# A quantized cross attention on one fixed timetable of units, with norms, routing and ranks in set places between them

### Which function is being tuned?

```python
x = x + _L1_attn_ref(_layernorm(x), ...)
x = x + _L1_xattn_ref(_layernorm(x), ctx_2048, ...)      # the stage that changes
x = x + _L1_ffn_ref(_layernorm(x), ...)                  # 16 experts, top 4 of a router
# _L1_xattn_ref
q = (x @ Wq + bq).reshape(1, B * N, H, hd)
kv = (cond @ Wkv + bkv).reshape(1, -1, 2, H, hd)
...
q = _fq_sym(q, axis=-1)          # scale by the largest of 16, round, clip to +-127
k = _fq_sym(k, axis=-1)
v = _fq_sym(v, axis=2)
attn = jnp.einsum('bhqd,bhkd->bhqk', q, k)
attn = jax.nn.softmax(attn.astype(jnp.float32), axis=-1)
attn = _fq_unsigned(attn, axis=-1)   # 0..255 of the row's largest
out = jnp.einsum('bhqk,bhkd->bhqd', attn, v)
return out @ Wp + bp
```

### What was edited?

The walk with its list of generators goes. Every engine now has a written-out loop over the same rounds (16 per tile, with three tiles' worth of rounds after the last), and each piece of the work beside the units has a fixed round `h` within a tile. The queries, the selection and the ranks remain generators on VectorE, one step per round. Nothing is run to its end at a tile's first head. The last step of the queries (`c1_Q3`, the clip that writes three copies) moves from VectorE to GpSimd. The exponentials have 5 buffers for 4, the rounded units 5 for 3, the turned pairs 3 for 2; the transposition stands 6 rounds behind the score for 5, the product with the values 9 for 8. The norm helpers are split by tile, and the selection and rank helpers (`dve_rank_a`, `dve_rank_b`) get `yield`s; the first layer runs these through at once as before.

```diff
-                self.ee = [wk(512) for _ in range(4)]
-                self.ei = [wk(256, BF) for _ in range(3)]
-                self.aT = [wk(512, BF) for _ in range(2)]
+                self.ee = [wk(512) for _ in range(5)]
+                self.ei = [wk(256, BF) for _ in range(5)]
+                self.aT = [wk(512, BF) for _ in range(3)]
...
-            def walk(self, q, begin, each, done):
...
+            def ln4(self, t):
+                p = (t + 3) // 2
+                return p if t % 2 and 2 <= p < B else None
+            def ln5(self, t):
+                p = (t - 3) // 2
+                return p if t % 2 and 0 <= p < B - 1 else None
...
             def tensor(self, q):
+                self.pe_q(q, 0)
+                self.pe_qt(q, 0)
+                for i, (t, h) in enumerate(self.rounds):
+                    if i < self.N:
+                        self.pe_scores(q, t, h)
+                    if 9 <= i < self.N + 9:
+                        u, g = self.unit(i - 9)
+                        if g == 3:
+                            self.pe_pv(q, u, 0)
+                        if g % 2 and g > 1:
+                            self.pe_pv(q, u, g // 2)
+                    if 6 <= i < self.N + 6:
+                        self.pe_turn(q, *self.unit(i - 6))
+                    if h == 0 and 2 <= t < T + 2:
+                        self.pe_o(q, t - 2)
+                    if h == 2 and t + 1 < T:
+                        self.pe_q(q, t + 1)
+                    if h == 5 and self.ln4(t - 1):
+                        ln_turn(q, 4, self.ln4(t - 1), self.r1)
+                    if h == 8 and self.ln5(t) is not None:
+                        ln_turn(q, 5, self.ln5(t), self.r1)
+                    if h == 8 and self.ln5(t - 1) is not None:
+                        experts[1].pe_rank(q, self.ln5(t - 1), self.r1)
+                    if h == 11 and t + 1 < T:
+                        self.pe_qt(q, t + 1)
+                    if h == 12 and 1 <= t < T + 1:
+                        self.pe_ot(q, t - 1)
+                    if h == 15 and self.ln5(t) is not None:
+                        router_mms(q, 1, self.ln5(t), self.r1)
...
             def vector(self, q):
...
+                for i, (t, h) in enumerate(self.rounds):
+                    if 1 <= i < self.N + 1:
+                        self.dve_max(q, *self.unit(i - 1))
+                    if 3 <= i < self.N + 3:
+                        self.dve_round(q, *self.unit(i - 3))
...
+                    if h == 3 and t + 1 < T:
+                        queries.append(self.dve_queries(q, t + 1))
+                    steps(queries)
...
+                    if h == 9 and 1 <= t < T + 1:
+                        self.dve_on(q, t - 1)
...
+                    if h in (10, 11) and self.ln4(t):
+                        ln_stat(q, 4, 2 * self.ln4(t) + h - 10)
+                    if h in (14, 15) and self.ln4(t):
+                        ln_norm1(q, 4, 2 * self.ln4(t) + h - 14)
+                    if h in (2, 3) and self.ln5(t) is not None:
+                        ln_stat(q, 5, 2 * self.ln5(t) + h - 2)
+                    if h in (4, 5) and self.ln5(t) is not None:
+                        ln_norm1(q, 5, 2 * self.ln5(t) + h - 4, ends(4))
+                    if h == 1 and self.ln5(t - 1) is not None:
+                        rank.append(experts[1].dve_rank_a(q, self.ln5(t - 1)))
+                    if h == 9 and self.ln5(t - 1) is not None:
+                        rank.append(experts[1].dve_rank_b(q, self.ln5(t - 1)))
+                    steps(rank)
...
             def gpsimd(self, q):
+                rows_out = []
+                self.pool_Q3(q, 0)
+                for i, (t, h) in enumerate(self.rounds):
+                    if 1 <= i < self.N + 1:
+                        self.pool_nb(q, *self.unit(i - 1))
+                    if h in (3, 4) and self.ln5(t) is not None:
+                        ln_pow1(q, 5, 2 * self.ln5(t) + h - 3)
+                    if h == 9 and t + 1 < T:
+                        self.pool_Q3(q, t + 1)
...
+                    if h == 13 and self.ln5(t - 1) is not None:
+                        rows_out.append(experts[1].pool_scatter(q, self.ln5(t - 1)))
+                    if h % 2 == 0:
+                        steps(rows_out)
```

More of the change, by code:

```diff
@@ L237, in decoder, with ln_stat, ln_pow1 @@
         ln_before = {}
+        def ln_stat(q, s, t):
+            e = q.e
+            q.wait_ge(*x_ready(s, t))
+            e.bn_stats(st[:, t, :], x[:, t, :]).then_inc(*q.step())
+            q.wait_ge(q.chain())
+            e.bn_aggr(mv[:, t, :], st[:, t, :]).then_inc(*q.step())
+            q.wait_ge(q.chain())
+            e.tensor_scalar(ve[:, t:t + 1], mv[:, t, 1:2], 1e-5, None, ALU.add).then_inc(*up("ve", s, t))
+        def ln_pow1(q, s, t):
+            q.wait_ge(at("consts", "half"), at("ve", s, t))
+            q.e.tensor_tensor(rstd[:, t:t + 1], ve[:, t:t + 1], half[:, :], ALU.pow).then_inc(*up("rstd", s, t))
@@ L239, in ln_stats, with ln_norm1 @@
+        def ln_norm1(q, s, t, base=()):
+            if s not in (2, 5):
+                before = ln_before.get((s, t // 2))
+                q.wait_ge(at("ln_t", *before) if before else None)
+            q.wait_ge(at("rstd", s, t), at("ve", s, t), *base)
+            q.e.tensor_scalar(normed(s, t), x[:, t, :], mv[:, t, 0:1], rstd[:, t:t + 1],
+                              ALU.subtract, ALU.mult).then_inc(*up("xn", s, t))
         def ln_stats(q, s, p):
-            e = q.e
             for t in (2 * p, 2 * p + 1):
[L242 to L247, removed]
+                ln_stat(q, s, t)
@@ L249, in ln_pow @@
         def ln_pow(q, s, p):
             for t in (2 * p, 2 * p + 1):
-                q.wait_ge(at("consts", "half"), at("ve", s, t))
-                q.e.tensor_tensor(rstd[:, t:t + 1], ve[:, t:t + 1], half[:, :], ALU.pow).then_inc(*up("rstd", s, t))
+                ln_pow1(q, s, t)
         def ln_norm(q, s, p, base=()):
             for t in (2 * p, 2 * p + 1):
-                if s not in (2, 5):
-                    before = ln_before.get((s, p))
-                    q.wait_ge(at("ln_t", *before) if before else None)
@@ L259, in ln_norm @@
[L259 to L261 removed]
+                ln_norm1(q, s, t, base)
         def ln_turn(q, s, p, ring):
@@ L942, in vector @@
                     if b > 1:
-                        experts[0].dve_rank_b(q, b - 2)
-                experts[0].dve_rank_a(q, B - 2)
-                experts[0].dve_rank_b(q, B - 2)
+                        steps([experts[0].dve_rank_b(q, b - 2)], 99)
+                steps([experts[0].dve_rank_a(q, B - 2)], 99)
+                steps([experts[0].dve_rank_b(q, B - 2)], 99)
             def scalar(self, q):
@@ L1177, in dve_rank_b @@
                     e.max(w8[:, t, :], Ia[:, t, :]).then_inc(*q.step())
+                yield
                 q.wait_ge(q.chain())
@@ L1547, in __init__ @@
             def __init__(self):
-                wk = Work(work, 0, 9700)
+                wk = Work(work, 0, 8460)
                 self.am, self.qf = wk(16), wk(256)
@@ L1554, in __init__ @@
                 self.se, self.rs = [wk(16) for _ in range(2)], wk(16)
-                self.ee = [wk(512) for _ in range(4)]
-                self.ei = [wk(256, BF) for _ in range(3)]
-                self.aT = [wk(512, BF) for _ in range(2)]
+                self.ee = [wk(512) for _ in range(5)]
+                self.ei = [wk(256, BF) for _ in range(5)]
+                self.aT = [wk(512, BF) for _ in range(3)]
                 self.On, self.OnT = wk(256), halves(wk(256))
                 self.r1, self.r2, self.r3, self.bO = (0, 1), (2, 3, 4), (5, 6), (7,)
-                self.units = [(t, h) for t in range(T) for h in range(H)]
+                self.N = H * T
@@ L1562, in unit @@
+                self.rounds = [divmod(i, H) for i in range(H * (T + 3))]
             def unit(self, n):
-                return self.units[n] if n >= 0 else (-1, -1)
-            def walk(self, q, begin, each, done):
[L1567 to L1596, removed]
@@ L1602, in pe_queries, with pe_qt @@
                 pair_mms(q, PS[bk][:, 0:256], [(xnt(t)[k], wq1[:, k, :]) for k in range(2)]).then_inc(*up("c1_q", t))
-                for _ in range(7):
-                    yield
+            def pe_qt(self, q, t):
                 bk, free = banks.take(self.r1, ("c1_qt", t), [("c1_q3", t)])
@@ L1696, in dve_queries, with dve_max @@
                 q.wait_ge(q.chain())
[L1697 to L1720, removed]
-            def dve_exp(self, q, t, h):
+                e.tensor_scalar(qf, qf, MAGIC, MAGIC, ALU.add, ALU.subtract).then_inc(*up("c1_qr", t))
+            def dve_max(self, q, t, h):
                 q.wait_ge(at("c1_s", t, h), at("c1_nb", t - 1, h), *ends(4))
@@ L1727, in dve_round @@
                 n = H * t + h
-                q.wait_ge(at("c1_exp", t, h), at("c1_at", *self.unit(n - 3)))
```

(133 more changed lines are left out.)

58 lines of the change are left out of this document (16 added, 42 removed).

### What does the profiler show before the change?

One profiled execution on the slowest core, in us unless ns is written; L12 is line 12 of the kernel. 1 busy time (PEld: TensorE's weight loads), 2 busy tenths in 40 slices (PEclk: granted clock), 3 DMA queues, 4 the chain that ended last, 5 costly groups with the idle time before them and its releaser, 6 DMA issues.

```text
span 1548.4 us, 25829 instructions
## 1 busy us (share of the span) xinstructions
PE 1205.2 (78%) x8255; PEld 828.6 (54%) x8255; DVE 900.9 (58%) x2538; ACT 676.9 (44%) x1412; POOL 416.5 (27%) x666
## 2 busy tenths in 40 slices
PE   5699989983999997588987657666766657999982
PEld 3467757761666664365654435444444334787641
DVE  4546654662332222567666889888988863644344
ACT  2335544321211111144444879777977962333100
POOL 1001101347000000415221335443543442000366
PEclk8899999995999999588999788878977968999997
DMA  8746644012111112534420100000000003454333
GB/s 171 145 115 141 148 98 164 28 46 83 38 45 48 45 45 92 119 92 108 121 66 28 84 4 25 29 15 14 29 29 10 19 28 106 147 158 151 113 111 110
DMA packets 83200, 122.60 MB, mean 79 GB/s; under 512 B 13638, under 2 KB 71110, under 8 KB 79567
## 3 DMA queue, kind: packets, MB, share of 16 engines
q1 hardware_dynamic: 73852, 95.78, 23.3%
q0 software_dynamic: 9216, 25.18, 5.4%
HBM read 76.73 MB, written 43.78 MB: 78 GB/s over the span
## 4 chain that ended last, share of the span: by engine, by line
PE 46%; issue 16%; ACT 13%; DVE 10%; DMA 7%; POOL 5%; SPq 2%; another core or an unknown queue 0%; POOLq 0%; ACTq 0%; DVEq 0%
PE ps L219 14%; PE ps L1061 13%; ACT work L1781 7%; PE ps L1078 6%; ACT work L1788 3%; DMA W<-q_parts 3%; PE ps L414 2%; POOL xs_scratch L1366 2%; PE ps L1046 2%; PE ps L1070 2%; PE ps L434 1%; POOL work L1817 1%; DVE work L550 1%; POOL rstd L252 1%; PE ps L449 1%
## 5 line engine op out<-in xcount | busy, mean ns | idle before, releaser
L1061 PE MATMUL ps<-W,work 128*128 x628 | 225.4, 492 | 3.6 <-issue 3.2
L1781 ACT ACTIVATE work<-ps,work 128x512 f32<-128x512 f32 x256 | 203.6, 810 | 28.5 <-POOL work L1817 28.3
L1280 DVE TENSOR_TENSOR work<-work,ps 128x128 f32<-128x128 f32 (+1 forms) x118 | 49.7, 421 | 239.7 <-ACT work L1346 239.7
L1630 PE MATMUL ps<-SM,work 128*128 128x512 bf16 x256 | 113.9, 447 | 89.7 <-ACT work L1781 85.4
L550 DVE TENSOR_REDUCE work<-ps 128x2 f32<-128x512 f32 (+1 forms) x192 | 128.2, 686 | 88.0 <-PE ps L417 86.2
L1724 DVE TENSOR_REDUCE work<-ps 128x1 f32<-128x512 f32 x256 | 174.2, 681 | 6.7 <-PE ps L1630 6.4
L653 ACT ACTIVATE work<-ps 128x512 f32<-128x512 f32 x192 | 112.9, 601 | 110.5 <-PE ps L437 105.5
L1061 PEld LDWEIGHTS ps<-W,work 128*128 128x128 f32 x628 | 111.0, 191 | 68.4 <-issue 63.9
L252 POOL TENSOR_TENSOR rstd<-ve,half 128x1 f32<-128x1 f32 x96 | 53.1, 557 | 335.7 <-DVE ve L247 335.4
L1817 POOL TENSOR_SCALAR work<-work 128x1 f32<-128x1 f32 x256 | 97.5, 381 | 166.6 <-DVE work L1724 160.3
L1788 ACT COPY work<-ps 128x1024 bf16<-128x1024 bf16 x128 | 132.1, 1034 | 0.4 <-PE ps L1640 0.4
(11 more groups left out here) (246 smaller groups left out, 2401.2 us busy)
## 6 DMA issues: line engine op xcount, KB each, us to landing
work<-xs_scratch SPq DMA_DIRECT2D x118, 128.0 KB, 2.0
ys_scratch<-work SPq DMA_DIRECT2D x118, 128.0 KB, 1.9
q_parts<-work SPq DMA_DIRECT2D x48, 128.0 KB
W<-k_parts SPq DMA_DIRECT2D x48, 128.0 KB
W<-q_parts SPq DMA_DIRECT2D x16, 384.0 KB
W<-in_w_in SPq DMA_DIRECT2D x6, 1024.0 KB, 11.3
W<-q_parts SPq DMA_DIRECT2D x16, 256.0 KB
W<-in_w_out SPq DMA_DIRECT2D x1, 4096.0 KB, 20.1
```

Source lines behind the costliest of these rows:

```text
L1061: mm = q.e.matmul(PS[bks[c]][:, 0:N], self.XT[s % 2][:, k, :], w[:, k, bass.ds(regs[s] + 512 * c if c else regs[s], N)], start=k == 0, sto ...
L1630: q.e.matmul(PS[bk][:, :], self.q3T[t % 2][:, h // 2, :], kM[:, h, :], start=True, stop=True).then_inc(*up("c1_s", t, h))
L1781: q.e.activation(self.ee[n % 4], PS[banks.of["c1_s", t, h]][:, :], ACT.Exp, bias=self.nb[:, h:h + 1], scale=self.sq[t % 2][:, h:h + 1], ac ...
```

### How fast was the old version?

| what | us |
|---|---|
| median of three runs | 1552.43 |
| the profiled execution | 1550.18 (its span 1548.4) |
| first and last score product of the stage (L1630) start at | 853.7 and 1258.0 |
| busy in the whole span: TensorE, VectorE, ScalarE, GpSimd | 1205.2, 900.9, 676.9, 416.5 |

### What did the forecast say?

It saw no single engine limiting throughout, but VectorE and ScalarE nearly full after the change: 42.8 us plus about 2.5 for waits, 45.3 for 52, saving 50 us over seven and a half pairs, less 5: 1507 us, range 1493 to 1529.

### What happened to the run time?

The edit saved 1.5% of the run time.

The changed kernel takes 1528.08 us (median of four runs, 1526.59 to 1531.18) against 1553.42 us: a ratio of 0.9846, with a 95% interval of 0.9817 to 0.9875, so about 1.5% faster. Forecast were 1507 us, or 45 us off; 25 us came.

A forecast was written before the change was run, and what follows sets the result against it.

The forecast's parts named there:

- two terms of the sum and its floor: Second cross attention, two stretches: VectorE 43.9 us less 1.1 is 42.8, ScalarE 41.7; with 2.5 for waits, 45.3 for 52.
- VectorE waits in its own queue, the units stand behind it, and fixed places remove that: Thin stretches of second cross attention: VectorE waits on router, selection and power; spread pieces should be ready when it arrives.
- One or two more buffers: Second cross attention: one more buffer for exponentials and turned units, two more for rounded ones; no separate saving given.
- Less 1.1 us per pair for the operation moved to GpSimd: Second cross attention: one 0.55 us VectorE operation per tile goes to GpSimd, cutting VectorE's 43.9 us to 42.8.
- 2.5 us per pair for mutual waits, over seven and a half pairs: Second cross attention: 2.5 us allowed for VectorE and ScalarE waits; 6.7 us saved per pair, 50 us in all.
- the pattern of thin and full tiles: Second cross attention: 26 us stretches alternate, ScalarE busy 25.1 us and VectorE 24.1 in one kind, 16.6 and 19.8 in the other.
- The last routing may give back 5 us: End of second cross attention: routing of the last pairs now lies close to the stage's end and may cost 5 us.
- The other side: Strongest case against, second cross attention: units stay at 1.6 us and last routing moves later, 1565 us; chance of slower 0.03.
- Its first claim: Units of second cross attention: operations between them delay each maximum, with three score banks, so every unit takes 1.6 us.
- Its second: End of second cross attention: the last routing is pushed into the expert stage; no separate size given.

### Why was the prediction right in direction and too large in size?

In this section a unit is one head of one tile, a round is one unit's turn in the programs of the engines, and the bias is what GpSimd makes from a unit's maximum for ScalarE's exponential.

**The main cause: the fixed places keep the steps of the side work apart, and the long waits from one to the next go.** In the kernel before, TensorE issued no score product for 10 to 11 us in each of six pairs of tiles, and for 6.1 us once more, while router, selection, ranks and norm waited for one another across the engines. After the change no gap exceeds 2.6 us, and the six pairs of tiles that had the gaps take 285.6 us in place of 317.2. ScalarE's account of eight tiles shows what went. Before (959.14 to 1170.63 us, 211.5 us) it was busy for 170.6 us and waited as follows for the transposed norm of a later pair (L278), for the bias (L1781) and for the router's product (L295), in us, times and longest:

```profile
ACT xnT L278 <- PE ps L272: 25.3, 4, 6.3
ACT work L1781 <- POOL work L1817: 12.3, 14, 1.7
ACT ctxN L295 <- PE ps L219: 3.2, 4, 1.2
```

After (985.88 to 1177.10 us, 191.2 us) it was busy for 172.0 us, and the waits for the norm and the router are gone; those for the bias (L1765) and for transposed units (L1772) are left, which adds up to the whole:

```profile
ACT work L1765 <- POOL work L1798: 15.8, 28, 1.3
ACT work L1772 <- PE ps L1618: 3.3, 4, 0.8
```

With the timetable and its buffers kept, but router, selection and ranks pulled together to within one to two rounds of each other, the kernel took 1555.5 us, a ratio of 1.0014 (0.9993 to 1.0035) to the kernel before: without room between these few small operations nothing of the gain is left. That run undid both the distance and the division of the selection into single steps, so the share of each is not told apart. Nor did it bring back all the old waits: VectorE stood before the selection again, but ScalarE's long wait for the norm stayed away, and in its place the waits for the bias rose to 31.9 us in eight tiles. So room for the routing is shown to be needed, not to be all that made the gain; what the norm's new place is worth alone was not tried. Taking the old list of side work at two steps per round made the kernel slower, 1603.3 us, with gaps of over 8 us left at another place of the tile: it is not enough to start the side work earlier, a producer must be done when its consumer's turn comes. The Trainium skill, "PSUM — Partial Sum Buffer", section "Engine vs sequencer instructions", calls the queues of ScalarE, VectorE and GpSimd "strict FIFO". The traces agree: with the routing pulled together VectorE stood for 2.52 us before the selection, and the next unit's maximum behind it stood too.

**What failed: two terms of the sum and its floor.** The allowance for mutual waits was 2.5 us a pair where 4.8 were measured, the saving was counted over seven and a half pairs where the pattern occurred in six, and VectorE's work was taken as the floor where ScalarE, busy for 21.5 us of each tile and waiting for the rest, filled the time. They are taken in turn below, with what was right.

**"VectorE waits in its own queue, the units stand behind it, and fixed places remove that": right.** The forecast named this from the chain of waits, and the experiments bear it out. It saw only VectorE's part, though; in the gap TensorE's program stood as well, with waits of 2 to 3 us of its own, and ScalarE's for 6.3 us.

**"One or two more buffers": no part of the gain, and the forecast took no sum from them.** Deep buffers in the old walk gave 1551.8 us (ratio 0.9983), the timetable with the old buffers and old distances 1527.3 us. With the old buffers but the new, longer distance to the transposition (six rounds behind the score for five) it took 1565.9 us: VectorE waited 36 us in a window of 215 for buffers. The buffers serve the longer distance, and the longer distance served nothing that these runs can measure.

**"Less 1.1 us per pair for the operation moved to GpSimd": wrong.** With this operation, a clip of the queries, back on VectorE the kernel took 1524.2 us (ratio 0.9809), no slower than with it moved. The step that failed is to count work on VectorE as time of the stage. In the changed kernel ScalarE has the fuller account: in each tile of 23.9 us it was busy for 21.5 and waited 2.0 for the bias and 0.4 for transposed units.

**"2.5 us per pair for mutual waits, over seven and a half pairs": both sizes missed.** A pair of tiles took 52.9 us before and 47.6 after (317.2 and 285.6 over six), against 52 and 45.3 in the forecast: 5.3 us saved and not 6.7. ScalarE's waits alone are 2.0 + 0.4 us a tile, 4.8 a pair. And the pattern of thin and full tiles existed in six pairs only; the two tiles from the query copy for tile 1 to that for tile 3, which had no gap, took 41.1 us before and 43.6 after. So 6 x 5.3 = 32 us came where 7.5 x 6.7 = 50 had been forecast; the whole stage gained 33.1. What makes the bias late can be read from the trace. In 8 of the 28 waits, 8.0 of the 15.8 us, the maximum was ready 0.4 to 0.85 us before its bias, which stood on GpSimd behind a scatter of a finished pair's rows, as here (L1704 the maximum, L1381 the scatter, L1798 the bias, L1765 the exponential):

```profile
1020.77 0.68 DVE L1704 TENSOR_REDUCE work<-ps 128x1 f32<-128x512 f32 x1
1021.14 1.06 POOL L1381 DMA_INDIRECT xs_scratch<-W,work  x1 [0.18 <-issue]
1022.29 0.26 POOL L1798 TENSOR_SCALAR work<-work 128x1 f32<-128x1 f32 x1
1022.58 0.78 ACT L1765 ACTIVATE work<-ps,work 128x512 f32<-128x512 f32 x1 [1.34 <-POOL work L1798]
```

In the other 20, 7.8 us, the maximum itself came late: VectorE went over to it without a pause from side work such as the selection or a norm. What moving either would give back was not tried. A new wait of about 1 us per tile on VectorE, for a product issued one round before, was: with its consumer moved by a round the kernel took 1529.2 us, no faster.

**"The last routing may give back 5 us": right in kind, too small.** From the last score product to the end the kernel takes 9.8 us longer, and 8.8 of these lie before the last pair's norm, which starts 12.8 us after that product before the change and 21.5 after it. The routing of the last pair but one now falls behind the last unit; its eight scatters of 0.96 us on GpSimd stand ahead of the two powers that the last pair's norm needs, and VectorE waits 6.21 us. With the powers issued first this wait was 0.44 us, this last stretch was 5.2 us shorter (295.0 us for 300.2), and the kernel took 1520.6 us. The 5.2 us are rough: in single traces of other runs that kept the timetable and this wait the stretch took 295.6 to 301.5 us.

**The other side came in part, and small.** Its first claim was that the operations between the units delay each maximum, so that every unit stays at 1.6 us. Such delays are 20 of the bias waits above, but they cost 7.8 us in eight tiles, about 1 us a tile, and a unit took 285.6 / 192 = 1.49 us over twelve tiles, against 317.2 / 192 = 1.65. Its second, that the last routing is pushed into the expert stage, is the loss just told.

### What carries over to other kernels?

Where several engines run fixed programs, place a chain of small operations that crosses engines so that each link has time to finish before the next engine reaches its consumer; here neither starting the chain earlier nor more buffers replaced this. Before multiplying a saving by the number of tiles, count in the trace in how many the pattern occurs, and take the floor from the engine that stays busy once the gaps are gone. After moving work towards the end of a stage, look at what now stands ahead of the first operation of the next stage in each engine's program.

### What did the runs show of the hardware?

Nothing new in kind, but some sizes were not expected. The clip of 128 x 768 into bf16 took 0.55 us on VectorE and 0.83 us on GpSimd, so the move was cheap, if useless. And eight indirect scatters back to back hold GpSimd for about 10 us (1237.71 to 1247.58 us, 0.96 us each with 0.30 between), long enough to delay two 0.55 us operations behind them by more than the stage's pairs had each gained. A single scatter of about 1 us between units held up a bias whose maximum was ready by 0.4 to 0.85 us.
